# A state-space, attention and expert stack on eight cores: in_proj by tiles, other places for K copies, the z norm and a GpSimd wait

## The chip, the cores and the metric

One Trainium2 chip, eight NeuronCores, one program on all of them. The time is that of the slowest core, in device microseconds. Each core takes half of the 512 positions of one of four sequences; no core waits for another. Engines are named as in the profile: PE is TensorE, DVE is VectorE, ACT is ScalarE, POOL is GpSimd, and SP issues most transfers.

## The reference, cut to what matters

```python
# layer 0: selective state space model over the context, gated by the normed x
x_ = einsum(in_proj_w, ctx);  u = silu(causal_conv4(x_) + conv_b)
dt_lo, B, C = split(x_proj_w @ u)
delta = softplus(dt_proj_w @ dt_lo + dt_proj_b);  A = -exp(A_log)
# for every position t and each of 16 states n:
state = state * exp(delta * A) + (delta * u) * B
y     = sum_n state * C
x = x + tanh(g0) * swap((y + D * u) * silu(z)),   z = layernorm(x)
x = x + tanh(g1) * ffn0(layernorm(x))        # 2 experts, top 1, 2048 hidden
x = x + tanh(g2) * cross_attention(layernorm(x), ctx)   # 16 heads, K and V from ctx
x = x + tanh(g3) * moe(layernorm(x))         # 16 experts of 352, top 4
```

## The kernel before, in words

Every engine has its own instruction stream, written out by hand in one function per engine; semaphores are all that orders them. Products with weights are made at nearly fp32 accuracy from parts: a matrix is split into a rounded high part (ScalarE, `front_high`, `back_high`, L838 and L844) and a low rest (GpSimd, `front_low`, `front_half`, L1477 and L1485), and TensorE makes three products of them (`passes`, L278). A "front" is 128x1024 of weights, landed in one of three raw buffers; SP issues front i when front i-3 has been split.

**Head.** TensorE waits for the identity, runs WARM_START products of 128x128 into an unused bank (`keep_clock`, L534), then in_proj (L542): two chunks k of the context's features by four channel tiles m, in the order of PROJECTED, all of k=0 and then all of k=1, 512 columns each. ScalarE copies each tile to a padded buffer (`pad`, L886 and L888) and starts the convolution in place (`current_tap`, L893); VectorE adds the earlier taps of tiles 0 to 2 (L1155), and TensorE makes the convolution of tile 3 (L549). `silu_u` (L898, L901) gives u; x_proj (L554) gives the rows of dt, B and C, which go to DRAM and come back as broadcast rows; dt_proj (L559) and the softplus, in parts on ScalarE and VectorE (`rounding_rest` L1186, `relu_and_log`, `step_size`), give delta. Between VectorE's CAST of front 3 (L1195) and `rounding_rest` nothing stands. GpSimd splits fronts 0 to 2, makes the low part of B and C, the norm of z (L1525), front 3's low part, and delta times u (L1521).

**Scan.** State by state, n = 0 to 15. VectorE makes half of the inputs (L1215), GpSimd the other half (L1516); ScalarE makes four decays exp(delta A) (L956), two PSUM banks deep, so each waits for the scan two places back; VectorE runs four scans (L1221). GpSimd multiplies the states by the row of C (L1541), the last pair of the last state is VectorE's (L1244), and TensorE sums the products in PSUM (`sum_states`, L591). TensorE fills its time with the 32 "units" of V and K: six before the scan, then PER_STEP[n] in state n, the rest (`late_units`) behind the scan. Each TensorE state is: the broadcast row of B for the next state (`b_row`, L582), the units, and the sums of the state before. A K unit also needs `key_squares` (L516) of the unit two before. Two banks take turns, so a unit waits for the copy (`copy_kv`, on ScalarE, L850 or L855 and L856) of the unit two before it. HIGH_AT says behind which state ScalarE rounds a weight front, LOW_AFTER behind which two states GpSimd makes the two halves of its low part. In state n ScalarE copies the first unit of state n behind its last decay, and a second one behind the second decay of state n+1.

**Behind the scan.** VectorE waits for ScalarE's silu of z (L971) and gates y (L1250); TensorE transposes it; VectorE adds it to x (L1254) and norms the result (L1129). TensorE makes late K units around the transposes and around the first two hidden tiles (`hidden`), then alternates between hidden tiles and `project` for 32 tiles, and attention and the expert layer follow.

Of the kernel before, what the change touches and what calls it, by code (L numbers as in the profile page):

```python
# [26 lines left out]
P = 128  # L27
# [8 lines left out]
KV = T // P  # L36
KV_BANK, KV_BANKS = 5, 2
Y_BANK, B_BANK, DA_BANK, DA_BANKS = 0, 2, 3, 2
WARM_START, WARM_NORM, WARM_QUERIES = 6, (11, 14), 4
DT_BANKS = (0, 2, 3, 4)  # L40
NS = 16
TAPS = 4
# [60 lines left out]
def build_stack(nc, x_tok, x_nat, ctx_feat, w_kv, w_fc, w_q, w_gu, w_back, in_proj, x_proj, dt_proj,  # L103
                cols, router, topk_idx, topk_w, out_att, out_moe):
    with ExitStack() as stack:
# [243 lines left out]

        KV_UNITS = GROUPS * KV + HEADS  # L350
        BEFORE_SCAN = 6
        PER_STEP = [2, 2, 2, 2, 2, 1, 1, 2, 1, 1, 2, 1, 1, 1, 1, 1]

        HIGH_AT = {0: 4, 1: 5, 4: 6, 11: 7, 13: 8, 15: 9}
        LOW_AFTER = [(0, 1, 4), (2, 3, 5), (5, 7, 6), (12, 13, 7), (14, 15, 8)]

        def pool_tiles(n):
            return 2 if n else 0
# [134 lines left out]
        def _(pe):  # L493
# [42 lines left out]

            pe.wait_ge(s_idm, 2)
            keep_clock(WARM_START, bank[7])
            for k in range(KC):
                pe.wait_ge(s_ci[k], 32)  # L540
                for m in PROJECTED:
                    ins = pe.matmul(bank[m][:], unit(IN_W + k)[:, m * P:(m + 1) * P], unit(CTX_RAW + k), start=k == 0, stop=k == KC - 1)  # L542
                    if k == KC - 1:
                        ins.then_inc(s_ip, 1)

            pe.wait_ge(s_cdiag, TAPS)
            pe.wait_ge(s_carry, PROJECTED.index(ON_PE) + 1)
# [103 lines left out]

            pe.wait_ge(s_xh, TOK)
            hidden(0)
            key_squares(late_units[2] - first_key - 2)
            kv_unit(late_units[2])
            key_squares(HEADS - 2)
            pe.wait_ge(s_kve, KV_UNITS - 1)
            hidden(1)
# [174 lines left out]
        def _(act):  # L833
# [75 lines left out]
            current_tap(2)  # L909
            front_high(0)  # L910
            silu_u(0)
            front_high(1)
            silu_u(1)
            silu_u(3)
            silu_u(2)
            act.preload_act_table_set("natural_log_exp_and_others")
            front_high(2)
            act.wait_ge(s_xds, 2)
            act.activation(xdb_hi, xdb, ACT.Copy).then_inc(s_xdh, 1)
# [25 lines left out]
            for n in range(NS):  # L945
                for m in range(KD):
                    r = n * KD + m

                    if r >= DA_BANKS:
                        act.wait_ge(s_scan, r - DA_BANKS + 1)  # L950
                    else:
                        act.wait_ge(s_rl, DT_BANKS.index(DA_BANK + r) + 1)
                    if n == 0:
                        act.wait_ge(s_dl, m + 1)

                    act.activation(decays(r), unit(DELTA + m), ACT.Exp, scale=neg_a[:, m * NS + n:m * NS + n + 1]).then_inc(s_da, 1)  # L956
                    if n == 0:
                        for u in ((), (2,), (3,), (4, 5))[m]:
                            copy_kv(u)
                    elif m == 0:  # L960
                        if n - 1 in HIGH_AT:
                            front_high(HIGH_AT[n - 1])
                    elif m == 1:
                        for u in step_units[n - 1][n > 1:]:
                            copy_kv(u)
                    elif m == KD - 1:
                        if n == NS - 1:
                            front_high(HIGH_AT[n])
                            act.preload_act_table(ACT.Silu)
                            act.wait_ge(s_zn, KD)  # L970
                            act.activation(flat(Z, 2), flat(Z, 2), ACT.Silu).then_inc(s_sz, 1)  # L971
                            act.preload_act_table_set("natural_log_exp_and_others")
                        copy_kv(step_units[n][0])
            ln_rstd(0, 0)
            ln_rstd(0, 1)
            copy_kv(late_units[0])
# [5 lines left out]
            for t in range(FFN_M):  # L982
# [1 line left out]
                if t >= 2:  # L984
                    act.wait_ge(s_sqd, t - 1)
                act.activation(half(LEAKY, t % 2), hidden_cols(t), ACT.Prelu, alpha=0.25).then_inc(s_lk2, 1)
                if t == 0:
                    copy_kv(late_units[2])
                if t % 2 == 1 and t // 2 + 2 < FC_FRONTS + 2:
                    front_high(FC_AT + t // 2 + 2)  # L990
                back_high(t)
# [123 lines left out]
        def _(dve):  # L1115
# [77 lines left out]
            i = ROUNDED_BY_DVE  # L1193
            dve.wait_ge(s_fl[i % RAWS], 16 * (i // RAWS + 1))
            dve.tensor_copy(front_parts(i)[0], f_raw[:, i % RAWS, :]).then_inc(s_fhd, 1)  # L1195
            for m in range(2):
                rounding_rest(m)
            for m in range(2):
# [274 lines left out]
        def _(pool):  # L1473
# [46 lines left out]
                pool.wait_ge(s_dd, m + 1)  # L1520
                pool.tensor_tensor(unit(DU + m), unit(DELTA + m), unit(DU + m), ALU.mult).then_inc(s_du, 1)  # L1521

            pool.wait_ge(s_rz, 1)
            for m in range(KD):
                pool.tensor_scalar(z[:, m, :], unit(X_NAT + m)[:, HALF:T], mv[:, m, 0:1], rz[:, m:m + 1], ALU.subtract, ALU.mult)\  # L1525
                    .then_inc(s_zn, 1)
            front_low(ROUNDED_BY_DVE)
            for m in range(KD):
                delta_u(m)
# [1 line left out]
            for n in range(NS):  # L1531
                if n + 1 < NS and pool_tiles(n + 1):
                    scan_inputs(n + 1)
                for m in range(0, KD if n < NS - 1 else PAIR, PAIR):
                    pool.wait_ge(s_scan, n * KD + m + PAIR)
                    if m == 0:
                        pool.wait_ge(s_cc[n % 2], 16 * (n // 2 + 1))
                    if n >= 2:
                        pool.wait_ge(s_yacc, (n - 2) * PAIRS + m // PAIR + 1)
                    rows = half(CC, n % 2).unsqueeze(1).broadcast_to([P, PAIR, HALF])  # L1540
                    pool.tensor_tensor(prod[n % 2][:, m:m + PAIR, :], units(STATE + KD * (n % 2) + m, PAIR)[:, :, HALF:T], rows, ALU.mult)\  # L1541
                        .then_inc(s_prod, 1)
                for first, second, i in LOW_AFTER:
                    if n in (first, second):
                        front_half(i, n == second)
# [109 lines left out]
```

## Time and profile before

| | us |
|---|---|
| three runs | 590.16, 578.94, 578.53 |
| median | 578.94 |
| profiled execution | 577.21 |
| its span, slowest core (7) | 575.2 |
| fastest core (4) | 567.8 |

The span runs from the first to the last instruction of a core. In a timeline row the first number is the start in us from the core's own span start, the second the duration; the square bracket holds the idle time before it and what ended it. TensorE's products overlap a little, so a row of sixteen is shorter than sixteen single durations. A fp32 product that is not split is two records.

### The profile page before, as it was taken

How to read it: one execution, taken by the hardware profiler on the slowest of the kernel's cores; microseconds unless marked ns; L12 is line 12 of the kernel's file. 1: busy time of each engine (PE TensorE's matmuls, PEld its weight loads, DVE VectorE, ACT ScalarE, POOL GpSimd, SP SyncE). 2: the span in 40 equal slices, each digit the busy share in tenths (PEclk: the TensorE clock that was granted, in tenths of full speed). 3: DMA queues.
4: the chain of work that ended last, by engine and by line, in shares of the span. 5: the costliest groups of instructions: out<-in, count | busy, mean ns of one | idle time of the engine just before them, and what ended most of it. 6: DMA issues, size and time to landing. Idle time of an engine off the chain costs nothing.

```text
span 575.2 us, 8782 instructions; the slowest of 8 cores (567.8 to 575.2 us)
## 1 busy us (share of the span) xinstructions
PE 542.3 (94%) x3006; PEld 431.5 (75%) x3006; DVE 419.0 (73%) x661; ACT 344.9 (60%) x660; POOL 370.6 (64%) x259
## 2 busy tenths in 40 slices
PE   7899989987899999988999998989999999999997
PEld 4366544443588999866778887878999999999996
DVE  1779999898479789967878788855655655555564
ACT  3988667675457566555758686645555455455551
POOL 2599999896046465653786777617766767767661
PEclk9979989998999999999899999999999999999999
DMA  7484355631366789451242413115765665666540
GB/s 179 142 150 85 93 101 110 139 70 45 68 193 199 245 253 285 146 195 64 74 142 79 147 38 109 38 74 155 209 185 168 199 184 175 191 189 189 172 147 36
DMA packets 26300, 81.46 MB, mean 142 GB/s; under 512 B 3105, under 2 KB 5297, under 8 KB 26130
## 3 DMA queue, kind: packets, MB, share of 16 engines
q1 hardware_dynamic: 25664, 80.21, 48.7%
q10 hardware_dynamic: 594, 0.71, 0.5%
q8 instruction: 24, 0.39, 0.3%
q14 instruction: 18, 0.15, 0.1%
HBM read 79.74 MB, written 1.16 MB: 141 GB/s over the span
## 4 chain that ended last, share of the span: by engine, by line
PE 43%; DVE 7%; issue 3%; ACT 2%; POOL 0%; DVEq 0%; ACTq 0%
PE bank L278 42%; DVE p_lo L1411 1%; DVE arena L1378 1%; PE bank L717 1%; DVE nb L1367 1%; DVE k_parts L1338 1%; ACT f_hi L838 0%; DVE bn L1122 0%; PE bank L695 0%; POOL f_lo L1485 0%; DVE rr L1374 0%; DVE arena L1353 0%; DVE ssq_q L1344 0%; ACT p_hi L1070 0%; ACT xn_hi L866 0%
## 5 line engine op out<-in xcount | busy, mean ns | idle before, releaser
L1485 POOL TENSOR_TENSOR f_lo<-f_raw,f_hi 128x512 fp32r<-128x512 f32 x124 | 186.3, 1522 | 123.6 <-ACT f_hi L838 123.6
L278 PE MATMUL bank<-xn_hi,f_hi 128*128 128x256 f32 x472 | 133.2, 283 | 1.8 <-POOL f_lo L1485 1.1
L278 PE MATMUL bank<-xn_hi,f_lo 128*128 128x256 f32 x472 | 133.3, 283 | 0.0
L278 PE MATMUL bank<-xn_lo,f_hi 128*128 128x256 f32 x472 | 132.5, 283 | 0.0
L278 PE MATMUL bank<-b_hi,k_parts 128*128 128x512 f32 x304 | 107.3, 394 | 3.1 <-DVE k_parts L1285 2.5
L1118 DVE TENSOR_TENSOR b_lo<-arena,b_hi 128x512 fp32r<-128x512 f32 x76 | 83.2, 1095 | 36.8 <-ACT b_hi L844 36.6
L278 PEld LDWEIGHTS bank<-xn_hi,f_hi 128*128 128x128 f32 x472 | 90.2, 191 | 6.2 <-POOL f_lo L1485 1.3
L278 PEld LDWEIGHTS bank<-xn_lo,f_hi 128*128 128x128 f32 x472 | 89.8, 191 | 2.7
L278 PEld LDWEIGHTS bank<-xn_hi,f_lo 128*128 128x128 f32 x472 | 90.3, 191 | 0.0
L1221 DVE TENSOR_TENSOR_SCAN arena<-bank,arena 128x512 f32<-128x512 f32 x64 | 73.3, 1204 | 3.2 <-ACT bank L956 2.7
L838 ACT ACTIVATE f_hi<-f_raw 128x1024 fp32r<-128x1024 f32 x70 | 73.5, 1055 | 2.4 <-DMA f_raw<-w_fc 2.4
L844 ACT ACTIVATE b_hi<-arena 128x512 fp32r<-128x512 f32 x92 | 57.9, 630 | 21.9 <-PE bank L278 13.5
L278 PEld LDWEIGHTS bank<-b_hi,k_parts 128*128 128x128 f32 x304 | 57.4, 189 | 14.8 <-DVE b_lo L1118 4.4
L1100 ACT ACTIVATE arena<-bank 128x256 f32<-128x256 f32 x44 | 16.9, 385 | 83.4 <-PE bank L278 83.4
L278 PE MATMUL bank<-b_lo,k_parts 128*128 128x512 f32 x152 | 60.0, 395 | 0.0
L1451 DVE TENSOR_TENSOR bank<-bank,arena 128x256 f32<-128x256 f32 x44 | 19.0, 432 | 52.9 <-PE bank L278 48.8
L956 ACT ACTIVATE bank<-arena,neg_a 128x512 f32<-128x512 f32 x64 | 43.7, 693 | 20.4 <-DVE arena L1221 20.4
L1541 POOL TENSOR_TENSOR arena<-arena 128x512 f32<-128x512 f32 x31 | 39.1, 1280 | 6.3 <-PE bank L591 2.9
L1516 POOL TENSOR_TENSOR arena<-arena 128x1024 f32<-128x1024 f32 x15 | 35.7, 2379 | 0.9
L591 PE MATMUL bank<-arena,ident 128*128 128x512 f32 x64 | 31.8, 616 | 3.6 <-DVE arena L1244 3.1
L1560 POOL TENSOR_TENSOR v_parts<-values,v_parts 128x512 fp32r<-128x512 f32 x16 | 20.7, 1292 | 18.1 <-ACT v_parts L1013 18.0
L278 PEld LDWEIGHTS bank<-b_lo,k_parts 128*128 128x128 f32 x152 | 28.8, 190 | 3.2
(213 smaller groups left out, 1050.6 us busy)
## 6 DMA issues: line engine op xcount, KB each, us to landing
arena<-w_back SPq DMA_DIRECT2D x46, 512.0 KB, 4.8
f_raw<-w_gu SPq DMA_DIRECT2D x44, 512.0 KB, 4.2
f_raw<-w_fc SPq DMA_DIRECT2D x16, 512.0 KB, 6.5
f_raw<-w_kv SPq DMA_DIRECT2D x8, 512.0 KB, 6.4
arena<-rk_dram SPq DMA_DIRECT2D x8, 512.0 KB, 6.8
f_raw<-w_q SPq DMA_DIRECT2D x8, 512.0 KB, 4.8
arena<-bc_dram SPq DMA_DIRECT2D x15, 256.0 KB, 5.2
arena<-bc_dram SPq DMA_DIRECT2D x16, 128.0 KB, 5.4
```

The source lines that it names most:

```text
L278: ins = pe.matmul(out, w, m, start=first and n == 0, stop=last and n == len(terms) - 1)
L591: pe.matmul(bank[Y_BANK + pair][:], ident[:], prod[n % 2][:, pair * PAIR:(pair + 1) * PAIR, :], start=False, stop=n == NS - 1)\
L838: act.activation(front_parts(i)[0][:], f_raw[:, i % RAWS, :], ACT.Copy).then_inc(s_fh, 1)
L844: act.activation(b_hi[:, i % 2, :], b_raw[i % 4], ACT.Copy).then_inc(s_bh, 1)
L956: act.activation(decays(r), unit(DELTA + m), ACT.Exp, scale=neg_a[:, m * NS + n:m * NS + n + 1]).then_inc(s_da, 1)
L1118: dve.tensor_tensor(b_lo[:, i % 2, :], b_raw[i % 4], b_hi[:, i % 2, :].bitcast(F32), ALU.subtract).then_inc(s_blo, 1)
L1221: dve.tensor_tensor_scan(state, decays(r), state, 0.0, ALU.mult, ALU.add).then_inc(s_scan, 1)
L1451: dve.tensor_tensor(gated(), bank[4 + t % 3][:, HALF:T], half(SILU_G, t % 2), ALU.mult).then_inc(s_gt, 1)
L1485: ins = pool.tensor_tensor(lo[:, n], f_raw[:, i % RAWS, n], hi[:, n].bitcast(F32), ALU.subtract)
L1516: pool.tensor_tensor(units(STATE + KD * (j + 1) - k, k), units(DU + KD - k, k), rows, ALU.mult).then_inc(s_inp, 1)
L1541: pool.tensor_tensor(prod[n % 2][:, m:m + PAIR, :], units(STATE + KD * (n % 2) + m, PAIR)[:, :, HALF:T], rows, ALU.mult)\
L1560: pool.tensor_tensor(v_parts[:, 1, :, :], values[:, :, h * HD:(h + 1) * HD], v_parts[:, 0, :, :].bitcast(F32), ALU.subtract)\
```

## The change

in_proj goes by tiles: two tiles of k=0, the same two of k=1, then each other tile with both its chunks. WARM_START goes from 6 to 13. The norm of z moves from GpSimd to VectorE, between the CAST of front 3 and `rounding_rest`; front_high(1) moves behind the silus. One more unit is made within the scan, and two states' numbers of units are exchanged with neighbours; from state 6 on ScalarE copies a state's units in the next state, one behind the first decay (or front_high there) and the rest behind the second. Front 7 is rounded and its low part made a state earlier. GpSimd waits for VectorE's last C product before the low halves that follow the last state.

```diff
--- before.py
+++ after.py
@@ -36,7 +36,7 @@
 KV = T // P
 KV_BANK, KV_BANKS = 5, 2
 Y_BANK, B_BANK, DA_BANK, DA_BANKS = 0, 2, 3, 2
-WARM_START, WARM_NORM, WARM_QUERIES = 6, (11, 14), 4
+WARM_START, WARM_NORM, WARM_QUERIES = 13, (11, 14), 4
 DT_BANKS = (0, 2, 3, 4)
 NS = 16
 TAPS = 4
@@ -349,10 +349,11 @@
 
         KV_UNITS = GROUPS * KV + HEADS
         BEFORE_SCAN = 6
-        PER_STEP = [2, 2, 2, 2, 2, 1, 1, 2, 1, 1, 2, 1, 1, 1, 1, 1]
-
-        HIGH_AT = {0: 4, 1: 5, 4: 6, 11: 7, 13: 8, 15: 9}
-        LOW_AFTER = [(0, 1, 4), (2, 3, 5), (5, 7, 6), (12, 13, 7), (14, 15, 8)]
+        PER_STEP = [2, 2, 2, 2, 2, 1, 2, 1, 1, 2, 1, 1, 2, 1, 1, 1]
+
+        FIRST_KEYS = 5
+        HIGH_AT = {0: 4, 1: 5, 4: 6, 10: 7, 13: 8, 15: 9}
+        LOW_AFTER = [(0, 1, 4), (2, 3, 5), (5, 7, 6), (11, 12, 7), (14, 15, 8)]
 
         def pool_tiles(n):
             return 2 if n else 0
@@ -536,12 +537,19 @@
 
             pe.wait_ge(s_idm, 2)
             keep_clock(WARM_START, bank[7])
-            for k in range(KC):
-                pe.wait_ge(s_ci[k], 32)
-                for m in PROJECTED:
-                    ins = pe.matmul(bank[m][:], unit(IN_W + k)[:, m * P:(m + 1) * P], unit(CTX_RAW + k), start=k == 0, stop=k == KC - 1)
-                    if k == KC - 1:
-                        ins.then_inc(s_ip, 1)
+
+            def in_proj(m, k):
+                return pe.matmul(bank[m][:], unit(IN_W + k)[:, m * P:(m + 1) * P], unit(CTX_RAW + k), start=k == 0, stop=k == KC - 1)
+
+            pe.wait_ge(s_ci[0], 32)
+            for m in PROJECTED[:2]:
+                in_proj(m, 0)
+            pe.wait_ge(s_ci[1], 32)
+            for m in PROJECTED[:2]:
+                in_proj(m, 1).then_inc(s_ip, 1)
+            for m in PROJECTED[2:]:
+                in_proj(m, 0)
+                in_proj(m, 1).then_inc(s_ip, 1)
 
             pe.wait_ge(s_cdiag, TAPS)
             pe.wait_ge(s_carry, PROJECTED.index(ON_PE) + 1)
@@ -651,8 +659,6 @@
 
             pe.wait_ge(s_xh, TOK)
             hidden(0)
-            key_squares(late_units[2] - first_key - 2)
-            kv_unit(late_units[2])
             key_squares(HEADS - 2)
             pe.wait_ge(s_kve, KV_UNITS - 1)
             hidden(1)
@@ -909,11 +915,11 @@
             current_tap(2)
             front_high(0)
             silu_u(0)
-            front_high(1)
             silu_u(1)
             silu_u(3)
             silu_u(2)
             act.preload_act_table_set("natural_log_exp_and_others")
+            front_high(1)
             front_high(2)
             act.wait_ge(s_xds, 2)
             act.activation(xdb_hi, xdb, ACT.Copy).then_inc(s_xdh, 1)
@@ -960,8 +966,11 @@
                     elif m == 0:
                         if n - 1 in HIGH_AT:
                             front_high(HIGH_AT[n - 1])
+                        elif n > FIRST_KEYS:
+                            copy_kv(step_units[n - 1][0])
                     elif m == 1:
-                        for u in step_units[n - 1][n > 1:]:
+                        done = n > 1 if n <= FIRST_KEYS else n - 1 not in HIGH_AT
+                        for u in step_units[n - 1][done:]:
                             copy_kv(u)
                     elif m == KD - 1:
                         if n == NS - 1:
@@ -970,7 +979,8 @@
                             act.wait_ge(s_zn, KD)
                             act.activation(flat(Z, 2), flat(Z, 2), ACT.Silu).then_inc(s_sz, 1)
                             act.preload_act_table_set("natural_log_exp_and_others")
-                        copy_kv(step_units[n][0])
+                        if n < FIRST_KEYS or n == NS - 1:
+                            copy_kv(step_units[n][0])
             ln_rstd(0, 0)
             ln_rstd(0, 1)
             copy_kv(late_units[0])
@@ -984,8 +994,6 @@
                 if t >= 2:
                     act.wait_ge(s_sqd, t - 1)
                 act.activation(half(LEAKY, t % 2), hidden_cols(t), ACT.Prelu, alpha=0.25).then_inc(s_lk2, 1)
-                if t == 0:
-                    copy_kv(late_units[2])
                 if t % 2 == 1 and t // 2 + 2 < FC_FRONTS + 2:
                     front_high(FC_AT + t // 2 + 2)
                 back_high(t)
@@ -1193,6 +1201,10 @@
             i = ROUNDED_BY_DVE
             dve.wait_ge(s_fl[i % RAWS], 16 * (i // RAWS + 1))
             dve.tensor_copy(front_parts(i)[0], f_raw[:, i % RAWS, :]).then_inc(s_fhd, 1)
+            dve.wait_ge(s_rz, 1)
+            for m in range(KD):
+                dve.tensor_scalar(z[:, m, :], unit(X_NAT + m)[:, HALF:T], mv[:, m, 0:1], rz[:, m:m + 1], ALU.subtract, ALU.mult)\
+                    .then_inc(s_zn, 1)
             for m in range(2):
                 rounding_rest(m)
             for m in range(2):
@@ -1520,10 +1532,6 @@
                 pool.wait_ge(s_dd, m + 1)
                 pool.tensor_tensor(unit(DU + m), unit(DELTA + m), unit(DU + m), ALU.mult).then_inc(s_du, 1)
 
-            pool.wait_ge(s_rz, 1)
-            for m in range(KD):
-                pool.tensor_scalar(z[:, m, :], unit(X_NAT + m)[:, HALF:T], mv[:, m, 0:1], rz[:, m:m + 1], ALU.subtract, ALU.mult)\
-                    .then_inc(s_zn, 1)
             front_low(ROUNDED_BY_DVE)
             for m in range(KD):
                 delta_u(m)
@@ -1540,6 +1548,8 @@
                     rows = half(CC, n % 2).unsqueeze(1).broadcast_to([P, PAIR, HALF])
                     pool.tensor_tensor(prod[n % 2][:, m:m + PAIR, :], units(STATE + KD * (n % 2) + m, PAIR)[:, :, HALF:T], rows, ALU.mult)\
                         .then_inc(s_prod, 1)
+                if n == NS - 1:
+                    pool.wait_ge(s_plast, 1)
                 for first, second, i in LOW_AFTER:
                     if n in (first, second):
                         front_half(i, n == second)
```

## Rows read from the trace of the kernel before

**Rows 1.** The list of cores: span and mean granted TensorE clock.

```profile
core 2: 574.7 us, clock 0.991
...
core 7: 575.2 us, clock 0.985
```

**Rows 2.** The page: busy time, share of the span, instructions.

```profile
PE 542.3 (94%) x3006; PEld 431.5 (75%) x3006; DVE 419.0 (73%) x661; ACT 344.9 (60%) x660; POOL 370.6 (64%) x259
```

**Rows 3.** The timeline of TensorE, core 7: start, duration, line, operation, count, idle before.

```profile
1.63 2.93 PE L534 MATMUL bank<-ident 128*128 128x128 f32 x12 [1.63 <-POOL ident L1494]
6.49 10.12 PE L542 MATMUL bank<-arena 128*128 128x512 f32 x16 [1.93 <-DMA arena<-in_proj]
18.36 3.67 PE L549 MATMUL bank<-arena 128*128 128x512 f32 x8 [1.75 <-ACT arena L888]
```

**Rows 4.** The same of core 4.

```profile
6.38 7.13 PE L542 MATMUL bank<-arena 128*128 128x512 f32 x16 [1.82 <-DMA arena<-in_proj]
```

**Rows 5.** The same of core 2.

```profile
7.88 8.83 PE L542 MATMUL bank<-arena 128*128 128x512 f32 x16 [3.31 <-DMA arena<-in_proj]
```

**Rows 6.** The timeline of ScalarE, core 7, head.

```profile
14.13 0.60 ACT L886 ACTIVATE arena<-bank 128x512 f32<-128x512 f32 x1 [5.12 <-PE bank L542]
...
21.14 1.06 ACT L838 ACTIVATE f_hi<-f_raw 128x1024 fp32r<-128x1024 f32 x1
```

**Rows 7.** DMA issues from 8.8 to 9.3 us: count, size, us to landing.

```profile
f_raw<-w_kv SPq DMA_DIRECT2D x2, 512.0 KB, 10.3
```

**Rows 8.** The timeline of GpSimd, core 7, head.

```profile
30.21 4.82 POOL L1525 TENSOR_SCALAR arena<-arena,mv,rz 128x256 f32<-128x256 f32 x4
```

**Rows 9.** The timeline of VectorE, core 7, head.

```profile
28.09 1.00 DVE L1195 CAST q_hi<-f_raw 128x1024 fp32r<-128x1024 f32 x1
30.93 1.31 DVE L1186 SCALAR_TENSOR_TENSOR bank<-bank,arena 128x512 f32<-128x512 f32 x2 [1.84 <-ACT bank L939]
...
39.88 1.22 DVE L1215 TENSOR_TENSOR arena<-arena,bank 128x1024 f32<-128x1024 f32 x1 [0.36 <-POOL arena L1521]
```

**Rows 10.** The same view behind the scan: one tensor_scalar.

```profile
144.98 0.55 DVE L1129 TENSOR_SCALAR arena<-x_residual,mv,rz 128x512 f32<-128x512 f32 x1
```

**Rows 11.** The same view in the scan: its idle times.

```profile
94.95 4.57 DVE L1221 TENSOR_TENSOR_SCAN arena<-bank,arena 128x512 f32<-128x512 f32 x4 [1.20 <-ACT bank L956]
...
113.24 1.22 DVE L1221 TENSOR_TENSOR_SCAN arena<-bank,arena 128x512 f32<-128x512 f32 x1 [1.19 <-ACT bank L956]
```

**Rows 12.** The timeline of ScalarE, core 7, in the scan.

```profile
93.19 0.60 ACT L855 ACTIVATE arena<-bank 128x512 f32<-128x512 f32 x1 [2.04 <-PE bank L278]
```

**Rows 13.** The timeline of TensorE, core 7: B row of three states.

```profile
82.39 0.49 PE L582 MATMUL bank<-k_parts,ident_r 49*128 49x512 f32 x1
...
89.88 0.49 PE L582 MATMUL bank<-k_parts,ident_r 49*128 49x512 f32 x1
...
94.80 0.50 PE L582 MATMUL bank<-k_parts,ident_r 49*128 49x512 f32 x1
```

**Rows 14.** Busy time by stretch, granted clock, DMA share and GB/s last.

```profile
70.00:80.00 10.00, 8.01 (x22) 4.52 (x21) 9.93 (x9) 6.49 (x11) 8.71 (x7) 0.87 0.61 110
```

**Rows 15.** The timeline of VectorE, core 7, end of the scan.

```profile
135.35 3.59 DVE L1244 TENSOR_TENSOR arena<-arena 128x512 f32<-128x512 f32 x1
...
142.61 0.75 DVE L1254 SCALAR_TENSOR_TENSOR x_residual<-bank,gat,x_residual 128x512 f32<-128x512 f32 x1 [0.75 <-PE bank L609]
```

**Rows 16.** The timeline of GpSimd, core 7, there.

```profile
135.89 2.50 POOL L1485 TENSOR_TENSOR q_lo<-f_raw,q_hi 128x512 fp32r<-128x512 f32 x2
```

**Rows 17.** The timeline of VectorE, core 1, there.

```profile
135.34 0.86 DVE L1244 TENSOR_TENSOR arena<-arena 128x512 f32<-128x512 f32 x1
...
139.36 0.75 DVE L1254 SCALAR_TENSOR_TENSOR x_residual<-bank,gat,x_residual 128x512 f32<-128x512 f32 x1 [0.61 <-PE bank L609]
```

**Rows 18.** The timeline of TensorE, core 7, first hidden tiles.

```profile
152.18 1.03 PE L516 MATMUL bank<-arena,sel 128*16 128x512 f32 x2
...
154.72 1.03 PE L516 MATMUL bank<-arena,sel 128*16 128x512 f32 x2
```

## The prediction, made before the changed kernel ran

> **What bounds the kernel now.** The list of cores comes first: the program ends with its slowest core, and two stand close together, core 7 at 575.2 us and core 2 at 574.7 us [rows 1]. The page gives TensorE 94% of the span [rows 2]; the timelines then show where it is not the pace: the head, up to the first scan step, and the scan, where VectorE needs 5.7 us a state. From the feed-forward stage on TensorE's own products set the pace, so what is gained before it is kept to the end.
>
> Head, core 7: the warm-up products run from 1.63 us, then TensorE is idle 1.93 us until the data land, and in_proj takes 10.12 us [rows 3]. Core 4 did the same sixteen records in 7.13 us, after 1.82 us of idleness [rows 4]: 0.86 us a product of two records. So core 7 spent its first products at TensorE's 1.2 GHz level and the last at 2.4 GHz; core 2 took 8.83 us from 7.88 us on [rows 5]. The convolution of tile 3 on TensorE waits for ScalarE's copy and starts at 18.36 us, 1.75 us after in_proj's end [rows 3]; x_dbl, dt_proj and softplus follow in a chain. ScalarE's copy of the first tile starts at 14.13 us, that is 4.23 us ahead of the convolution [rows 6].
>
> **The change, part by part.** (a) *in_proj tile by tile, WARM_START 6 to 13.* Seven more warm-up products at 2.93/6 = 0.49 us would end at 8.0 us, 1.5 us past the landing; they end earlier if the clock rises under them. The only idle stretch between warm-up and in_proj is gone, and I take core 4's rate for the whole of in_proj and a start at 7.0 us. Tile 0 is ready after three products and the 0.35 us that lay between a finished tile and the copy on core 4's pattern (an estimate): 7.0 + 2.6 + 0.35 = 9.95. ScalarE's order gives the convolution at 9.95 + 4.23 = 14.2, when in_proj (7.0 + 7.1) has just ended. Gain 18.36 - 14.2 = 4.2 us. Bounds: start at 6.5 gives 4.6. If nothing rises before in_proj, its sixteen records take 0.86 us each from 8.0 us, ending at 21.7, and the head is 3.4 us later. I take 4.2, since the longest idle stretch that kept the clock up (core 4's 1.82) is longer than what now remains. On core 2 the data come at 7.88, past the end of the warm-up, so an idle stretch remains: the gain is 18.46 (16.71 + 1.75) less 7.88 + 2.95 + 4.23 = 15.1, or 3.4 at full rate, and 1.7 if its slow stretch (8.83 - 7.13) comes again; I take 2.5 between them.
>
> (b) *front_high(1) moved behind the silus.* 1.06 us of ScalarE [rows 6] leave the way of silu_u(1), (3), (2). TensorE's convolution alone takes 3.67 us [rows 3], with x_dbl's products behind it in order, and hides it: nothing of its own. What it buys is cover: the third front's transfer needs 10.3 us to land [rows 7], issued by 9.2 us, so a ScalarE that is 4 us earlier finds it at 19.5 us, before front_high(2) needs it. What moves late: front_low(1), on GpSimd, by some 2 us, and with it front 4 and the store of B and C behind it in SP's queue. GpSimd's row of state 1 is then wanted about when it lands; VectorE needs the product only two scans later. Nothing.
>
> (c) *Norm of z from GpSimd to VectorE.* Off GpSimd go 4.82 us [rows 8]. VectorE waited only 0.36 us for GpSimd's delta_u before its first state [rows 9]; that is all that this end brings: 0.4 us. On VectorE four ops of 128x256 cost at least half of a 128x512 tensor_scalar of 0.55 us [rows 10], 1.1 us, and at most the 4.82 that GpSimd needed. They stand behind the CAST, which ended at 29.1 us, and before rounding_rest, where VectorE idled 1.84 us waiting for ScalarE [rows 9]. I take 1.1, the nearest row being the same operation on the same engine: hidden. At the upper end 3.0 us are not. That tensor_scalar takes 1.07 ns a column, with GpSimd idle at the time. The Trainium skill (VectorE: DVE Perf Modes, Mode 2x_2P) has fp32 tensor_scalar from SBUF to SBUF at two elements a cycle through both ports, and (SBUF — State Buffer, SBUF: two separate sides) says such an op and a GpSimd op lock each other out for a whole instruction; by that the four ops could sit behind GpSimd. The measured 1.07 ns a column does not agree with that mode, which would halve it.
>
> (d) *Scan: one unit more, K copies one state later.* VectorE lost 1.20 us before state 9 and 1.19 us before state 12, each time waiting for a decay of ScalarE [rows 11]. ScalarE itself sat 2.04 us in front of the copy of a K unit [rows 12] that TensorE had not made: a state with two K units costs TensorE 7.49 us (82.39 to 89.88), one with a single unit 4.92 [rows 13]. The new order issues the copies behind the next state's first decays, when the unit is done: these 2.4 us can go. But TensorE's load over states 6 to 14 becomes 7.49 + 2 x 4.92 = 17.33 us in three states, against VectorE's (113.24 - 94.95 - 1.19) = 17.1: no slack. And around state 5 its mean clock is 0.87 over ten microseconds, 2.6 us at the lower level, 1.3 us of work lost [rows 14], with a double state right behind now. A lag of over 2 us again holds a copy, and a decay behind it. I leave 1.1 of the 2.4 us: gain 1.3, bounds 2.4 gained and, if every double state's excess of 7.49 - 5.7 reaches VectorE three times, 5.4 - 2.4 = 3.0 lost. The earlier front_high(7) swaps places with a copy: nothing.
>
> (e) *GpSimd waits for VectorE's last C product.* On core 7 that product took 3.59 us, while GpSimd ran the low halves of front 9 until 138.4 [rows 15, 16]; on core 1, at the same moment, 0.86 us [rows 17]. From the product to the update of x core 7 needs 7.26 us and core 1 4.02: 3.2 us, in which lie the product and the slower TensorE after its idle stretch. With the wait the product is alone on all cores. Core 7 gains 3.2; the others 0.2 at most, hidden by ScalarE's silu of z, which ends a microsecond after the product. Queued behind the wait are three halves of 1.25 us, needed 12 us later by the first hidden tile: nothing. The lock rule of the Trainium skill named under (c) (SBUF — State Buffer) agrees with core 7's row: an end at 138.9, a product's length behind GpSimd's last half.
>
> (f) *One K unit less behind the scan.* key_squares and kv_unit between hidden(0) and hidden(1) run from 152.18 to 154.72 [rows 18]: 2.5 us, on TensorE's own path, with ScalarE's copy in front of back_high(0) gone too. What follows waits in the same order. Bounds 1.5 (the unit alone) to 2.5; I take 2.5.
>
> **The sum.** Core 7: 4.2 + 0.4 + 1.3 + 3.2 + 2.5 = 11.6, span 563.6. Core 2: 2.5 + 0.4 + 1.3 + 2.5 = 6.7, span 568.0, and it is the slowest now. Around the span lie 577.21 - 575.2 = 2.0 us: 570.0. The profiled execution stands 1.7 us under the median of 578.94, as each execution draws its own delays; I add 1.0 and say 571.0.
>
> **Rivals.** *Every core gains what core 7 does* (0.22): a hit like core 7's product may be what sets most executions' slowest core. 578.94 - 11.6 = 567.3, down to 565.5. For it: the wait guards all cores. Against: core 2 lacks the hit and is only 0.5 us faster. *The head gives little* (0.20): the clock rises no earlier on the slowest core, or the landings set it; (d) and (f) remain, 3.8 us, on core 2: 574.7 - 3.8 + 2.0 = 572.9, with the median's 1.7 and no scan gain 575.9. *The z norm waits for GpSimd* (0.06): 3.0 us of it uncovered, 571.0 + 3.0 = 574. By the skill's lock rule it would come out like this. *Slower, the scan turns TensorE-bound* (0.05): kv_unit waits for a bank that the later copy frees; each wait w adds to all ten states 6 to 15, with no slack against 17.1. The bank must be free some 1.6 us into a state and the copy ends about 1.2 into it. A copy that misses by a further decay and copy, 1.8 us, costs 18 us less the 8 of the rest: 589. It decides from w = 0.8 on. For it: no slack [rows 13]; against: only every third state is double. *My forecast* (0.47): 568.5 to 573.5.
>
> **Range and chances.** Low end 565.5, core 7's sum on the profiled scale; high end 576, the head's rival without scan gain. Two per cent, about what a measurement of this kernel tells from none, is under 567.4 or over 590.5. The first rival lies half under it, with a tail of the forecast: faster 0.20, slower 0.02, the same 0.78.
>
> **What would show it.** (a) in_proj near 7.1 us and the convolution's start near 14.2 on core 7. (c) VectorE's four ops at 1.1 us in all and rounding_rest still waiting for ScalarE. (d) VectorE's idle time in the scan near 1.1 us, and not in front of key states' first decay. (e) A last product of 0.7 us on every core. (f) No kv_unit between hidden(0) and hidden(1). It is wrong if in_proj still takes 9 to 10 us on the slowest core, or if TensorE shows no idle time in states 6 to 15 and VectorE does.

## The result, and the profile after

The changed kernel is slower by 1.3 per cent: 585.65 us, median of six runs (583.08 to 586.91), against 578.38 us for the kernel before in six runs beside it (575.07 to 590.16). The ratio is 1.0131, 95% interval 1.0100 to 1.0161. In some executions the cores of a die get a lower clock than usual and the time is some per cent longer; the ratios here are taken without such executions. The profiled execution took 585.64 us, with a longest span of 583.7. The forecast was 571.0 us, range 565.5 to 576.

The list of cores of the changed kernel shows where to look:

```profile
core 0: 565.7 us, clock 0.987
core 1: 572.5 us, clock 0.984
core 2: 578.9 us, clock 0.944
core 3: 581.8 us, clock 0.945
core 4: 566.2 us, clock 0.987
core 5: 570.9 us, clock 0.985
core 6: 583.7 us, clock 0.942
core 7: 580.5 us, clock 0.942
```

Two kinds of core, and the clock column tells them apart: before, the slowest two stood at 0.991 and 0.985 [rows 1]. The page, which is that of core 6, says where in the span the clock is lost, in fortieths of 14.6 us:

```profile
PEclk9768888888889999999899999999999999999999
```

Slices 2 to 12 hold no 9. The table by stretches gives the level: busy time of TensorE, its weight loads, VectorE, ScalarE and GpSimd, then the granted clock, DMA share and GB/s. First core 6, then core 0 of the same execution:

```profile
9.00:12.00 3.00, 3.00 (x9) 1.33 (x8) 0.00 (x0) 1.63 (x4) 2.35 (x1) 1.00 0.85 254
12.00:20.00 8.00, 8.00 (x17) 3.04 (x16) 7.39 (x11) 6.54 (x13) 2.00 (x1) 0.81 0.84 232
40.00:100.00 60.00, 60.00 (x175) 34.89 (x174) 56.45 (x51) 40.22 (x66) 53.51 (x35) 0.81 0.42 102
165.00:170.00 5.00, 5.00 (x27) 4.35 (x27) 3.75 (x6) 2.70 (x6) 2.97 (x2) 0.81 0.20 53
172.00:180.00 8.00, 6.83 (x42) 5.94 (x41) 5.37 (x8) 3.29 (x8) 2.98 (x3) 1.00 0.98 289
```

```profile
12.00:20.00 8.00, 7.97 (x19) 2.53 (x17) 6.45 (x10) 7.65 (x13) 2.56 (x5) 1.00 0.54 165
40.00:100.00 60.00, 56.99 (x186) 32.37 (x185) 57.55 (x51) 42.43 (x69) 56.28 (x37) 0.98 0.30 95
```

On core 6 TensorE gets 0.81 of its clock, a level between the two that the prediction reckoned with, from 12.0 us to 171.9 us by the record of the granted clock. Cores 2, 3, 6 and 7 all enter it between 11.8 and 12.0 us and leave it between 171.3 and 171.9 us; the other four never do. In the scan a core at the full clock keeps TensorE busy for 57 of 60 us; at 0.81 the same work doesn't fit, and it is busy for all 60. The products that sum the states show it, 698 ns each against 593, core 6 and then core 0, from 40 to 145 us:

```profile
L599 PE MATMUL bank<-arena,ident 128*128 128x512 f32 x60 | 34.1, 698 | 0.0
```

```profile
L599 PE MATMUL bank<-arena,ident 128*128 128x512 f32 x64 | 30.1, 593 | 0.0
```

VectorE then waits in the scan, through ScalarE, whose copy of a K unit waits for TensorE. Its scans between 42 and 150 us on core 6, 9.2 us idle in all, and on core 0, 2.1 us:

```profile
L1233 DVE TENSOR_TENSOR_SCAN arena<-bank,arena 128x512 f32<-128x512 f32 x64 | 74.4, 1210 | 9.2 <-ACT bank L962 8.5
```

```profile
L1233 DVE TENSOR_TENSOR_SCAN arena<-bank,arena 128x512 f32<-128x512 f32 x62 | 71.2, 1205 | 2.1 <-ACT bank L962 1.2 <-POOL arena L1528 0.4
```

ScalarE's copies of the K units in the same stretch, core 6 and then core 0, wait 11.2 and 2.4 us in all:

```profile
L861 ACT ACTIVATE arena<-bank 128x512 f32<-128x512 f32 x14 | 8.3, 594 | 11.2 <-PE bank L278 11.2
```

```profile
L861 ACT ACTIVATE arena<-bank 128x512 f32<-128x512 f32 x16 | 9.4, 587 | 2.4 <-PE bank L278 2.0
```

From the first state's inputs to the update of x the four cores at 0.81 take 108.4 to 109.7 us, the other four 99.5 to 99.7, the eight of before 99.5 to 102.7. The update comes at 137.72 on core 0 and at 149.11 on core 6:

```profile
149.11 0.75 DVE L1266 SCALAR_TENSOR_TENSOR x_residual<-bank,gat,x_residual 128x512 f32<-128x512 f32 x1 [0.66 <-PE bank L617]
```

Core 6 is 18.0 us longer than core 0: 2.7 us in the head (first inputs at 40.74 and 38.04; in_proj alone starts 1.5 later there), 8.7 in the scan, and about 4.4 in the 23 us behind it that still run at 0.81 (0.19 x 23, an estimate). The rest, 2.2, isn't traced; spans differ by as much among cores with the same clock.

The second thing that the traces show is in the head of a core with the full clock. TensorE and then VectorE, core 0:

```profile
1.63 4.61 PE L535 MATMUL bank<-ident 128*128 128x128 f32 x26 [1.63 <-POOL ident L1506]
6.07 7.03 PE L542 MATMUL bank<-arena 128*128 128x512 f32 x16
13.14 3.67 PE L557 MATMUL bank<-arena 128*128 128x512 f32 x8
```

```profile
23.61 6.57 DVE L1206 TENSOR_SCALAR arena<-arena,mv,rz 128x256 f32<-128x256 f32 x4
30.10 1.28 DVE L1194 SCALAR_TENSOR_TENSOR bank<-bank,arena 128x512 f32<-128x512 f32 x2
...
38.04 1.22 DVE L1227 TENSOR_TENSOR arena<-arena,bank 128x1024 f32<-128x1024 f32 x1
```

The convolution on TensorE starts at 13.14 us, against 18.36 on core 7 before [rows 3]: 5.2 us earlier. But `rounding_rest` starts at 30.10, against 30.93 [rows 9]. The norm of z stands in front of it with 6.57 us. Core 0 is the earliest of the eight. In the median of all cores the convolution moved from 18.3 to 14.9 us, and the first state's inputs from 39.8 to 40.1 (to 39.1 on the four cores with the full clock): next to nothing of it reached the scan. GpSimd at that time:

```profile
22.85 2.90 POOL L1489 TENSOR_TENSOR b_lo<-f_raw,b_hi 128x1024 fp32r<-128x1024 f32 x1
25.71 1.32 POOL L1519 TENSOR_TENSOR k_parts<-arena,k_parts 49x512 fp32r<-49x512 f32 x1
27.01 2.37 POOL L1489 TENSOR_TENSOR q_lo<-f_raw,q_hi 128x1024 fp32r<-128x1024 f32 x1
```

The durations of the four operations alone, in nanoseconds (shortest/median/longest):

```profile
L1206 DVE TENSOR_SCALAR arena<-arena,mv,rz x4: 402/1345/3711, 23.6 to 29.8; 128x256 f32<-128x256 f32 x4
```

The two short ones take 0.40 us. The longest takes 3.7 us, longer than any one GpSimd instruction there: it begins at 25.82, just after `k_parts` has begun, and ends at 29.53, 0.15 us behind `q_lo`. The first, 2.3 us, ends 0.15 us behind `b_lo`. On all eight cores each long one ends 0.15 to 0.16 us behind one of these two instructions; on the four cores at 0.81 there is one long one, and the four take 4.64 to 4.66 us.

### The profile page after: what moved, and what is told of

The parts are those of the page before. It is cut to its first block, busy times and chain, and to the rows that moved or that the text cites. A ratio compares the mean times of both kernels' runs of the same rounds, so it can differ in the third digit from the quotient of the medians.

```text
span 583.7 us, 8811 instructions; the slowest of 8 cores (565.7 to 583.7 us)
## 1 busy us (share of the span) xinstructions
PE 559.8 (96%) x3020; PEld 442.3 (76%) x3020; DVE 421.2 (72%) x665; ACT 345.0 (59%) x660; POOL 364.9 (63%) x255
## 4 chain that ended last, share of the span: by engine, by line
PE 43%; DVE 7%; issue 3%; ACT 2%; POOL 0%; DVEq 0%; ACTq 0%
PE bank L278 41%; DVE p_lo L1423 1%; DVE arena L1390 1%; PE bank L723 1%; DVE nb L1379 1%; DVE k_parts L1350 1%; ACT f_hi L844 0%; DVE bn L1130 0%; PE bank L701 0%; POOL f_lo L1497 0%; DVE rr L1386 0%; DVE arena L1365 0%; DVE ssq_q L1356 0%; ACT p_hi L1078 0%; ACT xn_hi L872 0%
## 5 line engine op out<-in xcount | busy, mean ns | idle before, releaser
L1126 DVE TENSOR_TENSOR b_lo<-arena,b_hi 128x512 fp32r<-128x512 f32 x76 | 81.8, 1076 | 35.8 <-ACT b_hi L850 35.5
L850 ACT ACTIVATE b_hi<-arena 128x512 fp32r<-128x512 f32 x92 | 57.9, 629 | 25.8 <-DMA arena<-w_back 11.4
L1549 POOL TENSOR_TENSOR arena<-arena 128x512 f32<-128x512 f32 x31 | 39.2, 1277 | 13.5 <-DVE arena L1233 13.1
L599 PE MATMUL bank<-arena,ident 128*128 128x512 f32 x64 | 36.2, 698 | 0.0
```

The costliest lines, as they stand in the source:

```text
L599: pe.matmul(bank[Y_BANK + pair][:], ident[:], prod[n % 2][:, pair * PAIR:(pair + 1) * PAIR, :], start=False, stop=n == NS - 1)\
L850: act.activation(b_hi[:, i % 2, :], b_raw[i % 4], ACT.Copy).then_inc(s_bh, 1)
L1126: dve.tensor_tensor(b_lo[:, i % 2, :], b_raw[i % 4], b_hi[:, i % 2, :].bitcast(F32), ALU.subtract).then_inc(s_blo, 1)
```

## The experiments

Theory 1: WARM_START 13 brings the 0.81 level, and the level costs more than the whole change gains. Rival: the change packs TensorE's work more densely (in_proj by tiles, one unit more in the scan), and that brings it. Theory 2: the norm of z on VectorE is locked out by GpSimd and eats the head's gain. The rest tests what (b), (d), (e) and (f) are worth.

In the table "at 0.81" counts cores over all runs of a kernel whose mean clock over the span is under 0.976, since only the profiled executions show the level itself; the last column is the median span of the other cores. Where too few executions remain for a ratio none is given. The runs were made in three rounds, e1 to e4, e5 to e8 and e9 to e12, with runs of the kernel before in each. Before has 571.5, 572.1 and 571.5 in the last column, with 16 of its 360 cores at 0.81; some tenths between two rounds mean nothing.

| run | what | us, median (runs) | ratio to before, 95% | at 0.81 | span, rest |
|---|---|---|---|---|---|
| after | the change | 585.65 (6) | 1.0131 (1.0100-1.0161) | 30 of 48 | 570.2 |
| e1_warm6 | after, 6 warm-ups | 581.69 (4) | - | 6 of 32 | 570.8 |
| e2_before_warm13 | before, 13 warm-ups | 585.38 (4) | 1.0123 (1.0056-1.0190) | 30 of 32 | 571.8 |
| e3_zpool | after, z norm on GpSimd | 583.04 (10) | 1.0089 (1.0059-1.0119) | 76 of 80 | 565.8 |
| e4_warm6_zpool | both | 572.48 (10) | 0.9896 (0.9863-0.9930) | 2 of 80 | 567.2 |
| e5_fh1_early | e4, front_high(1) early | 571.08 (4) | 0.9909 (0.9879-0.9938) | 0 of 32 | 566.4 |
| e6_no_pool_wait | e4 without (e) | 572.13 (4) | 0.9921 (0.9890-0.9952) | 0 of 32 | 566.5 |
| e7_old_scan | e4 without (d), (f) | 578.03 (10) | 1.0013 (0.9981-1.0044) | 6 of 80 | 572.2 |
| e8_before_zdve | before, z norm on VectorE | 579.68 (11) | 1.0044 (1.0006-1.0082) | 5 of 88 | 573.9 |
| e9_warm9 | e5, 9 warm-ups | 576.89 (4) | 0.9887 (0.9837-0.9938) | 4 of 32 | 565.1 |
| e10_warm13_rows32 | e5, 13 of 32 rows | 584.07 (5) | - | 12 of 40 | 567.8 |
| e11_warm13_best | e5, 13 warm-ups | 583.19 (4) | - | 18 of 32 | 564.4 |
| e12_no_warm | e5, no warm-up | 571.63 (4) | 0.9890 (0.9852-0.9928) | 6 of 32 | 566.2 |

**The clock.** Three runs change the one number, in both directions.

```diff
-WARM_START, WARM_NORM, WARM_QUERIES = 13, (11, 14), 4
+WARM_START, WARM_NORM, WARM_QUERIES = 6, (11, 14), 4
```

> The changed kernel with WARM_START back at 6, all else as changed. Theory A (the longer warm-up lets all cores run in_proj at the upper clock at the same moment, and that is what brings a granted clock of 0.81 on four cores from 9 to 165 us): no core at 0.81, every core's mean clock above 0.98, slowest span 568 to 574 us, time 570 to 576 us. Theory B (the clock falls because of the denser head or scan, whatever the warm-up): four cores stay at 0.94 mean clock, time 583 to 587 us. The z norm on VectorE stays slow either way (6.5 us for the four).

> The kernel before with WARM_START 13 alone. Theory A: some cores at a granted clock of 0.81 from about 9 us to the end of the scan; since the old order of units leaves TensorE more slack in the scan, the time is 578 to 585 us. Theory B: no core below a mean clock of 0.98, the head 2 to 4 us shorter, time 573 to 577 us.

Two of the four runs of e1 took 575.2 and 575.0 us with no core at 0.81; the other two, 588.2 and 615.7, hold the six cores that had it. The kernel before with thirteen warm-ups has 30 of 32 cores at 0.81 and is as slow as the whole change. Its core 5 in the scan:

```profile
40.00:100.00 60.00, 59.20 (x171) 34.10 (x171) 54.02 (x48) 38.55 (x63) 55.58 (x36) 0.81 0.40 92
```

So the denser order isn't needed for it, and the rival falls. Whether the early clock on all eight cores brings the level, or the longer run of products itself, these runs don't separate.

**The norm of z back on GpSimd**, with thirteen and with six warm-ups. e8 does the reverse to the kernel before.

```diff
-            dve.wait_ge(s_rz, 1)
-            for m in range(KD):
-                dve.tensor_scalar(z[:, m, :], ...
+            pool.wait_ge(s_rz, 1)
+            for m in range(KD):
+                pool.tensor_scalar(z[:, m, :], ...
```

> The changed kernel with the norm of z back on GpSimd, WARM_START 13. If VectorE's four ops sat behind GpSimd's (6.57 us instead of 1.1), the first scan starts 3 to 4.5 us earlier on every core. On cores at a clock of 0.81 TensorE paces the scan and part of this is lost; time 580 to 584 us. If the norm's place does not matter: 585.5 us as the changed kernel.

> The changed kernel with both back: WARM_START 6 and the norm of z on GpSimd. Theory A and the lock together: no core at 0.81, first scan earlier by 3 to 4 us than in the kernel with WARM_START 6 alone, time 566 to 572 us, under the kernel before. Theory B: 580 to 584 us.

> The kernel before with the norm of z on VectorE and nothing else. If VectorE's four ops lock against GpSimd's front_low: they take 4.5 to 6.6 us together, rounding_rest starts 3 to 4.5 us later and the time rises by 1.5 to 4 us (GpSimd's own chain is 4.8 us shorter). If the slowness in the changed kernel came from its different head: 1.1 to 1.5 us for the four, time within 0.5 us of the kernel before.

e3 and e4 differ in the number of warm-ups alone: 583.04 against 572.48 us, and 76 against 2 of 80 cores at 0.81. This is the cleanest pair for theory 1, 10.6 us. e4 against e1 prices the norm at 570.8 - 567.2 = 3.6 us of span (2.6 of time, if e1's two runs without a core at 0.81 are taken, 575.1). In the profiled executions this is 1.9 us at the first state's inputs (medians 41.5 and 39.6), less than the 3 to 4 that were expected, since VectorE now waits for GpSimd instead (see under front_high(1)), and 1.7 in the scan (99.4 and 97.7 us from there to the update of x), where VectorE on e1's core 5 waits 1.9 us in the second and third state and on e4's core 3 doesn't. In the kernel before it costs 573.9 - 572.1 = 1.8 us of span; there the four operations take 4.64 us on core 0, with one long one:

```profile
L1198 DVE TENSOR_SCALAR arena<-arena,mv,rz x4: 400/402/3669, 25.2 to 29.4; 128x256 f32<-128x256 f32 x4
```

**front_high(1).** With the norm back on GpSimd, VectorE waits for GpSimd's delta_u before the first state. e4, core 0, and under it GpSimd, which waited for ScalarE's rounded front:

```profile
39.70 1.22 DVE L1223 TENSOR_TENSOR arena<-arena,bank 128x1024 f32<-128x1024 f32 x1 [2.35 <-POOL arena L1529]
```

```profile
23.60 2.37 POOL L1485 TENSOR_TENSOR f_lo<-f_raw,f_hi 128x1024 fp32r<-128x1024 f32 x1 [1.85 <-ACT f_hi L844]
```

e5 puts front_high(1) in front of the last silu:

```diff
             silu_u(3)
+            front_high(1)
             silu_u(2)
             act.preload_act_table_set("natural_log_exp_and_others")
-            front_high(1)
```

> WARM_START 6 and the norm of z on GpSimd, as the fourth kernel, with front_high(1) between silu_u(3) and silu_u(2). In the fourth kernel VectorE waited 2.35 us for GpSimd's delta_u before its first state. If the late front_low(1) is the cause, this wait falls to 0.3 to 1 us and the time by 1 to 2 us, to 570.5 to 571.5 us. If silu_u(2) is held up instead, x_dbl ends 0.5 to 1 us later and nothing is gained.

```profile
37.74 1.22 DVE L1223 TENSOR_TENSOR arena<-arena,bank 128x1024 f32<-128x1024 f32 x1 [0.83 <-POOL arena L1529]
```

The wait falls to 0.83 us and the median first state from 39.6 to 37.9. The span gains 0.8 us; by the ratios e4 and e5 can't be told apart.

**GpSimd's wait.**

```diff
-                if n == NS - 1:
-                    pool.wait_ge(s_plast, 1)
```

> The fourth kernel without GpSimd's wait for VectorE's last C product. If the wait guards against a hit like core 7's in the kernel before: at least one core in the profile shows a last product of 2 us or more, and the time is 1 to 3 us over the fourth kernel's 572.5. If such a hit is rare or hidden by the silu: 0.86 us on every core and 572 to 573 us.

The last product takes 0.86 to 0.87 us on all eight cores without the wait and 0.69 with it. The stretch from the first inputs to the update of x is 97.3 us on four cores of e4 and on six of e6, and the span is 0.7 us shorter without the wait, no difference at this spread. The 3.59 us of core 7 before [rows 15] came on one of the 32 cores that were profiled without this wait (before, e2, e6 and e8); the others have 0.86 to 0.87.

**The old scan order**: PER_STEP, HIGH_AT, LOW_AFTER and the places of the copies as before, and the third late unit back behind the scan.

```diff
-        PER_STEP = [2, 2, 2, 2, 2, 1, 2, 1, 1, 2, 1, 1, 2, 1, 1, 1]
+        PER_STEP = [2, 2, 2, 2, 2, 1, 1, 2, 1, 1, 2, 1, 1, 1, 1, 1]
...
+            key_squares(late_units[2] - first_key - 2)
+            kv_unit(late_units[2])
```

> The fourth kernel with the scan's units, copies and fronts as before the change, and the third late unit back. By the prediction's steps (d) and (f) it is 3.8 us slower than the fourth kernel, 575.5 to 577 us, with 2.4 to 4 us of idle time of VectorE in the scan and a K unit between the first hidden tiles. If the denser scan cost what it saved: 573 to 574.5 us, only the late unit's 1.5 us.

The old order loses 5.0 us of span (572.2 against 567.2), 4.4 if each is set against the kernel before of its own round. The traces show where. The stretch from the first inputs to the update of x is 101.0 us in the median of the six cores with the full clock, against 97.7 in e4: 3.3 us are the scan's. VectorE on core 1 of e7, from 42 to 150 us, and one of its waits:

```profile
L1228 DVE TENSOR_TENSOR_SCAN arena<-bank,arena 128x512 f32<-128x512 f32 x64 | 73.4, 1205 | 4.6 <-ACT bank L963 4.1
```

```profile
96.98 4.57 DVE L1228 TENSOR_TENSOR_SCAN arena<-bank,arena 128x512 f32<-128x512 f32 x4 [1.47 <-ACT bank L963]
```

Four of the six have 4.6 us. The other two, 6.0 and 7.5, are those whose clock stood at half its full rate from 44 to 51 us; in e4 two cores have such a stretch and 3.9 us, the other six 1.0 to 1.4.

From the update of x to ScalarE's leaky ReLU of the second hidden tile it is 14.5 us on all cores of e4 and 17.0 on the six of e7: 2.5 us are the K unit's. e4, core 0, updated at 137.70, then e7, core 1, updated at 141.38:

```profile
152.17 0.36 ACT L996 ACTIVATE arena<-bank 128x256 f32<-128x256 f32 x1
```

```profile
158.43 0.36 ACT L993 ACTIVATE arena<-bank 128x256 f32<-128x256 f32 x1
```

e7 says one thing more. It differs from the kernel before in in_proj by tiles, in the place of front_high(1) and in GpSimd's wait, and it takes the same time (ratio 1.0013). Its convolution starts at 16.1 us in the median instead of 18.3, but the first inputs stay at 39.8. So what e4 gains over the kernel before comes from the scan's order and the K unit; e5's place of front_high(1) then brings the first inputs to 37.9.

**How many warm-ups.** e9, e11 and e12 set 9, 13 and 0 on e5; e10 has thirteen that read 32 rows.

```diff
-                    pe.matmul(out[:, 0:P], ident[:], ident[:], start=True, stop=True)
+                    pe.matmul(out[:, 0:P], ident[0:rows, :], ident[0:rows, :], start=True, stop=True)
```

> The best version so far (z norm on GpSimd, front_high(1) before silu_u(2), six warm-up products: 571.1 us) with nine. Theory: the lower granted clock (0.81) comes when in_proj runs at the 2.4 GHz level on most cores within the same few microseconds; nine products at 0.49 us end about at the landing, so a third to a half of the cores would start in_proj at full rate and show 0.81, and the time is set by one of them: 578 to 582. Rival: only an unbroken run of products from warm-up through in_proj brings it, which nine do not give on most cores: 570 to 572, as with six.

> The same version with thirteen warm-up products that read only 32 of the 128 rows; the length and the number of the products are unchanged, so TensorE is as busy in time with a quarter of the multiplications. Theory A, the dense stretch after the rise counts, whatever the warm-up multiplies: granted 0.81 on most cores, 580 to 583. Theory B, the multiplications of the warm-up count: fewer cores at 0.81, 570 to 575. If the clock does not rise in such a warm-up, in_proj takes 9 to 10 us again and the time is 570 to 573.

> The same version with thirteen full warm-up products, the one difference to it. Theory (the thirteen products bring the lower granted clock on nearly all cores, some 11 us a core): 580 to 583, and the cores that show the full clock have spans near 564, since in_proj starts at full rate there. Rival (the earlier start of the state loop shortens the limited stretch or avoids it): 574 to 578.

> The same version with no warm-up product at all. Theory: in_proj runs all its sixteen records at the 1.2 GHz level, 0.86 us each against 0.44, so x_dbl comes 3 to 4 us later than with six; no core shows 0.81; 573 to 575. Rival (the head has other waits that hide it, the landing of the weights above all): 571 to 572.

e11 shows both sides in one execution. It had the level on 18 of 32 cores, not on nearly all. Its cores:

```profile
core 0: 580.9 us, clock 0.939
core 1: 576.6 us, clock 0.944
core 2: 562.8 us, clock 0.993
core 3: 565.9 us, clock 0.991
```

Over its four runs the cores with the full clock have 564.4 us, 1.8 less than without warm-up in the same round, and those at 0.81 have 578.9. Nine warm-ups gave 572.2 and 569.8 us where no core had 0.81, and 581.6 and 584.0 where two had it; the median of all four, 576.89, tells more here than the ratio. That lies between its two expectations: some cores are hit, fewer than a third. None at all is as good as six, as the rival of e12 had it (its six cores at 0.81 are those of one execution of 606 us). In e10 each warm-up product takes as long as a full one at the lower level (5.9 us for all), but the clock rises at 10.8 to 13.5 us, as without any (9.5 to 13.1), the third case of its text; in_proj then takes 8.8 to 10.1 us (core 6):

```profile
1.62 5.91 PE L535 MATMUL bank<-ident 32*128 32x128 f32 x26 [1.62 <-POOL ident L1502]
7.46 10.11 PE L542 MATMUL bank<-arena 128*128 128x512 f32 x16
```

Its two executions with no core at 0.81 took 571.4 and 575.0 us. The other three had it on two to six cores all the same; why stays open, as the profiled execution is one of the two.

## Why the prediction was wrong

**(a), the step that failed.** Its two halves came out differently. The gain was right in its mechanism and about right in size: the warm-up ran into in_proj, in_proj took 7.0 to 7.2 us on the four cores with the full clock, and their convolution came at 13.1 to 15.0 where 14.2 was forecast. Core 7, for which it was forecast, was at 0.81 and came at 14.89. The cost was missing. The prediction let the clock be at one of two levels and bounded the unknown from above by a clock that rises late (3.4 us). It had no term for a clock that is cut once it has risen. That term is 10.6 us on the time (e3 to e4), net of what the earlier clock gives back, some 14.5 us on a core that is hit (578.9 less 564.4 in e11).

The Trainium skill has it (TensorE: Matmul & The Clock Gate, Part 1: The HAM clock gate, its note on the peak-current limiter): once a third core of a die runs dense matmuls, the clock goes to 13/16, within about 5 to 20 us. The level agrees with the 0.81 of the traces, and the start at 12 us lies some 4 to 7 us behind the rise. Weighed, the rule would have been a rival of its own and the one that ends slower. Two things differ here: cores are hit in pairs (2 and 3, 6 and 7 in the profiled execution), not a die at a time, and the level ends at 171 to 176 us with some 400 us of the span still to come. The measurement decides. That the level follows from the early clock on all eight cores at once is the likely reading, not a shown one.

What spoke for it in the trace of before, and was passed over, is that only part of the cores had the clock early there: its record of the granted clock has the first rise before 6 us on cores 2, 4 and 6 and at 10 to 14 us on the others, in line with in_proj's 10.12 us against 7.13 [rows 3, 4]. The change moves all eight before 8 us.

**The slower rival** named the right place, a scan bound by TensorE, and a price near the result (589), for a wrong cause: a bank that the later copy frees. No such wait shows: TensorE on core 6 has no idle time at its units, it is slow in them.

**(c) failed too.** "1.1 us, hidden" was 6.57 us on core 0, mostly not hidden. The prediction cited the lock rule of the Trainium skill (SBUF — State Buffer, SBUF: two separate sides) and set it aside, since 1.07 ns a column "does not agree" with the fast mode. That reading took one duration for a rate. The traces agree with the lock rule: each long operation ends 0.15 us behind a GpSimd instruction. With the second size at hand, 0.55 us for 512 columns [rows 10] and 0.40 for 256, the slope is (0.55 - 0.40)/256 = 0.58 ns a column and some 0.25 us are a fixed cost (an estimate from two sizes). That is close to the half of 1.07 that the prediction had looked for as the sign of the mode. The rival at 574 had the right mechanism, with a chance of 0.06, and the bound of 4.82 us was too low. What it costs in the end is 3.6 us of span, near the 3.0 of the rival.

**(b)** held in the changed kernel, but only because (c) had made VectorE late: without (c) the later front_high(1) shows as a wait of 2.35 us (e4), and in e7 nothing of the 2.2 us that the convolution gained reaches the first inputs. The step named what moves late, GpSimd's low part, and gave it cover that went with the neighbour.

**(d)** was too small: 3.3 us (e4 against e7) instead of 1.3, beyond the bound of 2.4. The bound came from the two largest stalls of core 7; in the trace of before its scans sit idle for 3.2 us in all, those of most other cores for 3.8 and those of e7 for 4.6, and the new order leaves 1.0 to 1.4. Against the kernel before itself the stretch from the first inputs to the update fell from 100.5 to 97.7, by 2.8 us. VectorE's idle time near 1 us came as forecast where the clock was full.

**(e)** was a mis-chosen sample. The product of 3.59 us on core 7 is real, but it is one core in 32. The wait saves 0.17 us on each of the others, and the stretch to the update of x is no shorter for it. Core 7's sum took 3.2 us for it; the forecast, which is core 2's sum, nothing.

**(f)** held: 2.5 us, as forecast (17.0 less 14.5).

Without (a)'s warm-ups and (c), the rest comes to 572.48 us, and with front_high(1) ahead of the last silu to 571.08, ratio 0.9909: this version beats both kernels. That it equals the forecast is chance: the forecast left out 10.6 us of loss and counted a head's gain that e7 doesn't show, while (d) gave more.

## What to carry to other kernels

Before a change makes TensorE's clock rise earlier on all cores, look at how many cores have the full clock at that moment now, and give the cut clock a price: work that fills 57 of 60 us at the full clock doesn't fit at 0.81. For a cost per column take two sizes of the same operation, never one duration; and before an operation goes to VectorE, look what GpSimd runs beside it. A gain that rests on one core's long instruction wants the same row of the other seven.

## What the hardware showed

- In the four profiled executions in which the clock rose before 8 us on all eight cores (after, e2, e3, e11) four, six, eight and four cores went to 0.81, always in whole pairs (0 and 1, 2 and 3, and so on), all of one execution within 0.6 us of each other, between 11.4 and 12.6 us, on both dies. In the ten others, where the clock rose that early on at most six cores, it came once, in e7 (cores 4 and 5, at 14.4 and 14.6 us). What decides which pairs are hit isn't settled, and no run sets the number of early cores by itself.
- The level lasted 159 to 164 us on all 24 cores on which it was recorded, broken by 3.4 to 6.8 us at the 1.2 GHz level near 30 us (3.4 more near 40 on one core), and did not come back in these executions, though TensorE is idle for only 3% of the time behind it, against 6% from 12 to 172 us (core 0 of the changed kernel). This length is no law: in some executions without a trace the mean clock of a core over the whole span is far lower, down to 0.81 in one of e8 (623.5 us) and 0.84 in one of e1 (615.7 us).
- Thirteen warm-up products that read 32 of 128 rows left the clock where no warm-up does; with all rows thirteen of them raised it before 8 us on every core.
- Six warm-up products bought nothing that can be measured: 571.08 us with them and 571.63 without (ratios to before 0.9909 and 0.9890), and in_proj took 8.5 to 9.9 us on the cores of both.
- A VectorE tensor_scalar beside GpSimd's split operations took up to 3.7 us instead of 0.40; four of them took 4.64 to 6.58 us on VectorE and 4.8 on GpSimd.
